# Reordering the first six steps of the last decoder block: the second half's query and key products, the coarse products and the first half's additions in new places

## The chip, the cores and the metric

One Trainium2 chip, eight cores, one program on all of them. The time is that of the slowest core in microseconds, from launch to the end of its work; the median of the runs counts. Each core does a share of the same work: four cores to each of two sequences of 1024 rows. The engines are named as in the profile: PE (TensorE, matrix products), PEld (its weight loads), DVE (VectorE), ACT (ScalarE), POOL (GpSimd), SP (SyncE, which here issues the DMAs).

## The reference

A layer norm feeds two branches whose results are added to the input: a small attention branch with a gated recurrence, and four decoder layers. Each decoder layer does this, for 1024 rows of 128 numbers, 16 query heads and 4 key/value heads of 64:

```python
h = rms(x) ; q, k, v = h @ wq, h @ wk, h @ wv
q = q * cos + rot_half(q) * sin ; k = k * cos + rot_half(k) * sin
attn = softmax(q @ k.T / 8 + causal) ; x = clip(x + (attn @ v) @ wo)
h = rms(x) ; gate = top-2 of softmax(h @ wr), over 8 experts
x = clip(x + sum_e gate_e * (silu(h @ wg[e]) * (h @ wu[e])) @ wd[e])
```

The change is in the fourth and last decoder layer, in its attention.

## The kernel before, in words

**Layers.** Every core holds all 1024 rows of its sequence for three decoder layers (`layer_block`, run three times). In the last one it needs only its own 256 rows, so `last_block` computes queries for those alone, and keys and values for all. The 256 own rows are two tiles, the first from the first half of the sequence (whose keys reach to key 512), the second from the second half (1024 keys).

**Groups and steps.** The own queries make four groups: group 0 and 1 are the first tile with the first and second set of heads, groups 2 and 3 the second tile. A group's scores are computed 128 keys at a time; that is a step. Groups 0 and 1 have three steps each (0 to 2, 3 to 5), groups 2 and 3 seven each (6 to 12, 13 to 19). The last step of a group takes two key tiles at once. In a step, PE computes the scores into one pair of PSUM banks in three split-precision terms and a fourth that subtracts a row maximum (`score`, line 1709), ACT takes exponentials (line 1607), DVE masks the four diagonal forms (`mask`, line 1412), and two steps later PE multiplies with the values (`mix`, line 1729) while DVE and POOL each add half of the exponentials to a running sum (`add`, lines 1426 and 1534). At a group's end PE sums that over the partitions (`denominators`, line 1673), ACT takes the reciprocal by logarithm and exponential (lines 654 and 656), ACT copies the mixed heads out of PSUM (`take`, line 1590), and POOL multiplies the two (`store`, line 1541). The score pair is single, so score s waits for exponential s-1.

**Beside the steps** stand units that prepare groups 2 and 3:

- `own_norm` 1 and `norm` (lines 783, 794) transpose the normalised rows of the second half, which DVE makes at line 464; ACT copies them out (lines 665, 662);
- `own_query` 2 and 3 and `key` (1, 0) and (1, 1) (lines 789, 743) project them. ACT copies the result to `raw` (line 641), SP issues four DMAs that swap its halves (line 419), DVE multiplies by the cosine (`cosines`, 474), POOL by the sine and adds (`sines`, 481 and 484), ACT rounds to the high part (`high`, 500), DVE subtracts for the low part (`low`, 512);
- `value` (1, 0) and (1, 1) (line 750), copied by ACT (647);
- `own_coarse` (line 776): an approximate score of 128 queries against 512 keys, two banks each, of which DVE takes row maxima. Group 2 (named `NEXT + 2`) has four against the first 512 keys (part 0, `TENSOR_REDUCE`, line 559) and four against the second (part 1, `CUSTOM_DVE_ANT_0`, line 561); likewise group 3. `maxima` (line 831) transposes them, ACT negates them (680), and SP issues two DMAs that lay them as a row (`shift_row`, 432); the fourth term of the group's first score waits for it;
- `own_branch` (line 1662), a product for the small attention branch that DVE adds (line 1464, `s_joined`), and `own_rows` (1666).

**What sets the order.** Each engine runs its own list in order; semaphores join them. The tables above `last_block` (lines 1288 to 1304) say at which step each engine reaches which unit: `OWN_BESIDE[(s, x)]` for PE, in four slots x of step s, and through `own_units(s)` for ACT and POOL; `OWN_MIXES`, `OWN_MASKS` and `OWN_ADDS` for steps 5 to 7, where the plain lag of two steps does not hold; `OWN_COSINES_AT`, `OWN_SINES_AT`, `OWN_HIGHS_AT` for the rotation, numbered 0 to 3 in the order own_query 2, key (1, 0), own_query 3, key (1, 1). `own_banks` deals five PSUM banks out in turn, in the order of the units, and `released` makes a product wait until the engine that read the bank's last content is done: for `denominators` that is ACT's logarithm (`s_logden`), for `own_branch` DVE's addition (`s_joined`). SP walks the units in order; after the third rotation it issues the loads of `wo`, `ln2`, `wr` and of four experts.

On ACT, a step is: the exponential, then the copies of the units, then `high`, then `maxima`, then `take`:

```python
exponentials(s)
for unit in own_units(s):
    if unit[0] in ("own_norm", "norm", "own_query", "key", "value", "denominators"):
        unit_at(*unit)
for r in OWN_HIGHS_AT.get(s, ()):
    high(act, m, plan, r)
```

## Time and profile before

| what | value |
|---|---|
| median of 3 runs | 1384.3 us (1380.35 to 1384.98) |
| profiled execution, its own time | 1382.96 us |
| its span on the slowest core (core 2) | 1381.2 us |
| spans of the other cores | 1371.2 to 1379.2 us |
| PE busy | 1235.8 us, 89% of the span |
| DVE, POOL, ACT busy | 936.9, 704.0, 637.0 us |
| mean granted clock of PE, core 2 | 0.954 |
| last block begins, on core 2 | 1257.2 us into the span |

All times below are microseconds from the start of the span of core 2. A timeline row is start, duration, engine, line, operation, what is written from what is read, and the count of merged instructions; the bracket, where there is one, is how long the engine had been idle before it and what ended that. A merged row's duration runs from the first start to the last end. A matmul in fp32 shows as several records.

### The profile page before, as it was taken

The numbers are of one execution on the slowest core, as the hardware profiler recorded it, in microseconds if no ns is written. First come the engines' busy times: TensorE is split into PE (matmuls) and PEld (weight loads), VectorE is DVE, ScalarE is ACT, GpSimd is POOL, SyncE is SP. The second block draws the span as 40 slices with busy tenths as digits, with TensorE's granted clock in tenths as the row PEclk, the third lists the DMA queues.
The fourth block names the chain that finished last, engine by engine and source line by source line (L and its number), as shares of the span: only waits on it lengthen the run. The fifth ranks groups of instructions, "written<-read, shape, count | busy, mean of one in ns | idle before, by whom it ended". The sixth has DMA issues, their size and how long they took to land. (4 is left out here: it accounts for less than half of the span.)

```text
span 1381.2 us, 22563 instructions; the slowest of 8 cores (1371.2 to 1381.2 us)
## 1 busy us (share of the span) xinstructions
PE 1235.8 (89%) x7678; PEld 733.8 (53%) x7678; DVE 936.9 (68%) x2023; ACT 637.0 (46%) x884; POOL 704.0 (51%) x724
## 2 busy tenths in 40 slices
PE   6988989998989979899989899898999998898777
PEld 3444445544458754455444687544544446775336
DVE  5966577699735586767996265767579854665854
ACT  5486555354434425454544344254445443434332
POOL 1023575576643346755656434376557564352461
PEclk9997999999999999999999999999999999999887
DMA  4011300000002322000000023210000000321101
GB/s 131 1 47 27 93 24 9 24 9 17 24 1 70 86 62 62 23 17 17 17 9 24 12 69 96 74 39 12 17 17 17 9 24 24 118 66 41 53 1 50
DMA packets 56960, 52.89 MB, mean 38 GB/s; under 512 B 10992, under 2 KB 45968, under 8 KB 56848
## 3 DMA queue, kind: packets, MB, share of 16 engines
q1 hardware_dynamic: 56848, 51.45, 13.7%
q8 instruction: 63, 1.03, 0.3%
q14 instruction: 49, 0.40, 0.1%
HBM read 33.12 MB, written 0.13 MB: 24 GB/s over the span
## 5 line engine op out<-in xcount | busy, mean ns | idle before, releaser
L1113 ACT ACTIVATE probs<-banks 128x768 f32<-128x768 f32 (+1 forms) x192 | 186.2, 970 | 214.7 <-PE banks L1183 199.1
L913 DVE TENSOR_TENSOR prob_sum<-prob_sum,probs 128x384 f32<-128x384 f32 (+1 forms) x192 | 193.1, 1006 | 61.4 <-POOL probs L1029 42.0
L1041 POOL TENSOR_TENSOR prob_sum<-prob_sum,probs 128x384 f32<-128x384 f32 (+1 forms) x192 | 223.8, 1166 | 5.1 <-POOL prob_sum L1041 4.9
L1203 PE MATMUL banks<-probs,values 128*64 128x512 f32 (+3 forms) x960 | 190.7, 495 | 0.0
L530 DVE TENSOR_REDUCE earlier<-banks 128x1 f32<-128x512 f32 x192 | 123.2, 682 | 67.2 <-PE banks L764 67.1
L1048 POOL TENSOR_TENSOR mixed<-mixed,recip 128x512 f32<-128x512 f32 x48 | 62.6, 1305 | 175.0 <-ACT recip L656 175.0
L1183 PE MATMUL banks<-qh,kh 64*128 64x512 f32 (+2 forms) x576 | 116.1, 416 | 34.4 <-ACT probs L1113 22.6
L764 PE MATMUL banks<-kh,qh 64*128 64x512 f32 (+3 forms) x576 | 125.5, 400 | 23.2 <-DVE maxima L532 17.4
L1029 POOL TENSOR_SCALAR_AFFINE_SELECT probs<-probs 128x256 f32<-128x256 f32 x168 | 87.2, 532 | 86.9 <-ACT probs L1113 83.0
L532 DVE CUSTOM_DVE_ANT_0 unused<-banks,causal 128x128 bf16<-128x128 f32 (+1 forms) x192 | 86.1, 485 | 64.4 <-PE banks L764 61.2
L1183 PEld LDWEIGHTS banks<-qh,kh 64*128 64x128 f32 x576 | 54.5, 188 | 133.4 <-issue 57.8
L481 POOL TENSOR_TENSOR swapped<-swapped,sin 128x512 f32<-128x512 f32 x64 | 89.1, 1391 | 65.2 <-DMA swapped<-raw 41.4
L957 DVE TENSOR_TENSOR probs<-banks,prob_sum 128x1024 f32<-128x1024 f32 x48 | 58.7, 1222 | 90.6 <-ACT prob_sum L1138 58.8
L764 PEld LDWEIGHTS banks<-kh,qh 64*128 64x128 f32 x576 | 62.4, 192 | 100.6 <-issue 61.2
L532 DVE CUSTOM_DVE_ANT_0 unused<-banks,causal,earlier 128x128 bf16<-128x128 f32 (+1 forms) x192 | 97.5, 544 | 25.6 <-PE banks L764 23.9
L1256 PE MATMUL banks<-wd,probs 128*128 128x128 f32 x768 | 95.3, 277 | 8.1 <-DVE x L965 8.1
L1256 PEld LDWEIGHTS banks<-wd,probs 128*128 128x128 f32 x768 | 92.3, 192 | 18.3 <-issue 16.0
L484 POOL TENSOR_TENSOR rotated<-rotated,swapped 128x512 f32<-128x512 f32 x68 | 93.5, 1374 | 16.1 <-DVE rotated L474 11.2
L1183 PE MATMUL banks<-shift_row,one 64*128 64x512 f32 (+2 forms) x576 | 97.8, 353 | 0.0
L1183 PE MATMUL banks<-ql,kh 64*128 64x512 f32 (+2 forms) x576 | 97.7, 352 | 0.0
L1183 PE MATMUL banks<-qh,kl 64*128 64x512 f32 (+2 forms) x576 | 97.6, 352 | 0.0
L1138 ACT ACTIVATE prob_sum<-banks 128x1024 f32<-128x1024 f32 x48 | 49.2, 1026 | 104.1 <-PE banks L1223 104.0
(273 smaller groups left out, 2410.0 us busy)
## 6 DMA issues: line engine op xcount, KB each, us to landing
swapped<-raw SPq DMA_DIRECT2D x272, 64.0 KB, 2.0
wgu<-in_wg_dram SPq DMA_DIRECT2D x56, 128.0 KB, 2.2
wgu<-in_wu_dram SPq DMA_DIRECT2D x56, 128.0 KB, 2.3
wd<-in_wd_dram SPq DMA_DIRECT2D x56, 128.0 KB, 2.4
wq<-in_wq_pairs_dram SPq DMA_DIRECT2D x4, 512.0 KB, 3.7
wo<-in_wo_pairs_dram SPq DMA_DIRECT2D x4, 512.0 KB, 3.8
shift_row<-maxrow SPq DMA_DIRECT2D x104, 2.0 KB
mixed<-in_x_dram SPq DMA_DIRECT2D x2, 256.0 KB, 3.5
```

Source lines behind the costliest of these rows:

```text
L481: pool.tensor_tensor(to, to, rope_tables(m, plan.ropes[r])[1], ALU.mult).then_inc(m.s_sin, 1)
L484: pool.tensor_tensor(m.rotated[r % ROPES][:, :], m.rotated[r % ROPES][:, :], to, ALU.add).then_inc(m.s_rotated, 1)
L530: dve.reduce_max(m.earlier[:, i, qb:qb + 1], bank[:, 0:HALF], AX.X).then_inc(m.s_max, 1)
L532: dve.tensor_tensor_reduce(out=m.unused[i][:, 0:keys], in0=bank[:, 0:keys], in1=m.causal[:, HALF - keys:HALF], scale=1.0, scalar=m.earlier ...
L764: mm = pe.matmul(m.bank[plan.banks[n][i]][:, 0:keys], m.qh[q_slot(h)][rows, qb * P:(qb + 1) * P], m.kh[k_slot(kh)][gp][rows, 0:keys], star ...
L913: dve.tensor_tensor(to, to, m.probs[s % PROBS][:, 0, column:column + HALF - q0], ALU.add).then_inc(m.s_add_v, 1)
L1029: pool.affine_select(out=part, in_=part, compare_op=ALU.is_ge, fill=0.0, base=0, pattern=[[0, 2], [1, P]], channel_multiplier=-1).then_inc ...
L1041: pool.tensor_tensor(to, to, m.probs[s % PROBS][:, 1, column:column + HALF - q0], ALU.add).then_inc(m.s_add_p, 1)
L1113: act.activation(to[:, :, q0:HALF], scores.rearrange("p (i q) -> p i q", i=2)[:, :, q0:HALF], ACT.Exp, scale=1.0 / math.sqrt(HD)).then_inc ...
L1183: mm = pe.matmul(scores[:, i * HALF + column:i * HALF + column + HALF - q0], stationary[rows, keys], moving[rows, q0:HALF], start=(x == 0 ...
L1203: mm = pe.matmul(heads[i * HD:(i + 1) * HD, q0:HALF], m.values[k_slot(kh)][:, (kt + x) % 4, g * HD:(g + 1) * HD], probs[:, i, column:colum ...
L1256: mm = pe.matmul(m.down_bank[:, tt * C:(tt + 1) * C], m.act_in[i % 2][:, f * HALF + tt * P:f * HALF + (tt + 1) * P], m.wd[:, i % WRING, f, ...
```

## The change

Only the order of the work in steps 0 to 7 of `last_block` changes; nothing is computed differently, and no instruction is added or removed.

- own_norm 1, norm, own_query 2 and key (1, 0) all stand in step 0, behind the first score; own_query 3 in step 1.
- The eight coarse products of group 2 stand two a step in steps 2 to 5 instead of all in step 5, with key (1, 1) and the two value units between them in steps 2 to 4. `maxima` of group 2 stands in slot 0 of step 5, ahead of the mixes of steps 3, 4 and 5, `denominators` 0 and the first two coarse products of group 3.
- own_branch moves from step 0 to step 6, and DVE's addition of it from step 1 to step 6.
- On DVE the additions of steps 1, 2, 4 and 5 move behind the maxima of their step, and the first two `low` move up to slot 0 of step 5; the cosines stand in steps 1, 2 and 5. On POOL, which gets a table of its own (`OWN_ADDS_BESIDE`), the additions move to steps 4 and 5, and the sines to steps 1, 2, 3 and 5.
- On ACT, `high` stands ahead of the units' copies in each step, in steps 2, 3, 5 and 6, and `take` 1 in step 6 instead of 7.

```diff
--- before.py
+++ after.py
@@ -1285,23 +1285,25 @@
 OWN_FIRST = [OWN_SEQUENCE.index((g, 0)) for g in range(len(OWN_GROUPS))] + [OWN_STEPS]
 OWN_SPLIT_STEPS, OWN_SPLIT_AFTER = (OWN_FIRST[3] + 2, OWN_FIRST[3] + 4), (OWN_FIRST[3], 0, OWN_STEPS)
 
-OWN_MIXES = {5: (3, 4, 5), 6: (), 7: ()}
-OWN_MASKS = {5: ((4,), (5,), ()), 6: ()}
-OWN_ADDS = {5: ((3,), (4,), (5,)), 6: (), 7: ()}
-OWN_TAKES = {4: 0, 7: 1, OWN_FIRST[3] + 1: 2, OWN_STEPS + 1: 3}
-
-OWN_BESIDE = {(0, 0): (("own_branch",),), (1, 0): (("own_norm", 1), ("norm", 1, 0)), (2, 0): (("own_query", 2), ("key", 1, 0)),
-              (3, 0): (("own_query", 3), ("key", 1, 1)), (4, 0): (("value", 1, 0), ("value", 1, 1)),
-              (5, 0): (("own_coarse", NEXT + 2, 0, 0), ("own_coarse", NEXT + 2, 1, 0)),
-              (5, 1): (("own_coarse", NEXT + 2, 2, 0), ("own_coarse", NEXT + 2, 3, 0), ("denominators", 0)),
-              (5, 2): tuple(("own_coarse", NEXT + 2, j, 1) for j in range(REP)) + (("maxima", NEXT + 2),),
-              (5, 3): (("own_coarse", NEXT + 3, 0, 0), ("own_coarse", NEXT + 3, 1, 0)),
-              (6, 0): (("denominators", 1), ("own_coarse", NEXT + 3, 2, 0), ("own_coarse", NEXT + 3, 3, 0)), (7, 0): (("own_coarse", NEXT + 3, 0, 1), ("own_rows",)),
-              (8, 0): (("own_coarse", NEXT + 3, 1, 1),), (9, 0): (("own_coarse", NEXT + 3, 2, 1), ("own_output", 0)),
-              (10, 0): (("own_coarse", NEXT + 3, 3, 1),), (11, 0): (("maxima", NEXT + 3),), (15, 0): (("denominators", 2),)}
+OWN_MIXES = {4: ((2,),), 5: ((), (3,), (4,), (5,)), 6: (), 7: ()}
+OWN_MASKS = {5: ((4,), (5,)), 6: ()}
+OWN_ADDS = {2: (), 3: ((1,),), 4: ((), (2,)), 5: ((), (), (4,), (5,)), 6: (), 7: ()}
+OWN_ADDS_BESIDE = {2: (), 3: (), 4: (1,), 5: (2, 4, 5), 6: (), 7: ()}
+OWN_TAKES = {4: 0, 6: 1, OWN_FIRST[3] + 1: 2, OWN_STEPS + 1: 3}
+
+OWN_BESIDE = {(0, 0): (("own_norm", 1), ("norm", 1, 0), ("own_query", 2), ("key", 1, 0)), (1, 0): (("own_query", 3),),
+              (2, 0): (("value", 1, 0), ("own_coarse", NEXT + 2, 0, 0), ("own_coarse", NEXT + 2, 1, 0)),
+              (3, 0): (("key", 1, 1), ("own_coarse", NEXT + 2, 2, 0), ("own_coarse", NEXT + 2, 3, 0)),
+              (4, 0): (("value", 1, 1), ("own_coarse", NEXT + 2, 0, 1), ("own_coarse", NEXT + 2, 1, 1)),
+              (5, 0): (("own_coarse", NEXT + 2, 2, 1), ("own_coarse", NEXT + 2, 3, 1), ("maxima", NEXT + 2)),
+              (5, 2): (("denominators", 0),), (5, 3): (("own_coarse", NEXT + 3, 0, 0), ("own_coarse", NEXT + 3, 1, 0)),
+              (6, 0): (("denominators", 1), ("own_branch",), ("own_coarse", NEXT + 3, 2, 0), ("own_coarse", NEXT + 3, 3, 0)),
+              (7, 0): (("own_coarse", NEXT + 3, 0, 1), ("own_rows",)), (8, 0): (("own_coarse", NEXT + 3, 1, 1),),
+              (9, 0): (("own_coarse", NEXT + 3, 2, 1), ("own_output", 0)), (10, 0): (("own_coarse", NEXT + 3, 3, 1),),
+              (11, 0): (("maxima", NEXT + 3),), (15, 0): (("denominators", 2),)}
+OWN_COSINES_AT, OWN_SINES_AT, OWN_LOWS_AT = {1: (0, 1), 2: (2,), 5: (3,)}, {1: (0,), 2: (1,), 3: (2,), 5: (3,)}, {5: (0, 1), 7: (2, 3)}
+OWN_HIGHS_AT = {2: (0,), 3: (1,), 5: (2,), 6: (3,)}
 OWN_END = (("denominators", 3), ("own_output", 1), ("own_turn",), ("own_router",))
-OWN_COSINES_AT, OWN_SINES_AT = {3: (0, 1), 4: (2,), 5: (3,)}, {3: (0,), 4: (1,), 5: (2, 3)}
-OWN_HIGHS_AT = {4: (0,), 5: (1, 2), 6: (3,)}
 
 
 def own_units(s):
@@ -1447,25 +1449,25 @@
                     for k in adds[x] if x < len(adds) else ():
                         if k >= 0:
                             add(k)
-                    if x == 3 and s == 5:
-
-                        low(dve, m, plan, 0)
-                        low(dve, m, plan, 1)
-                        for r in OWN_COSINES_AT[s]:
-                            cosines(dve, m, plan, r)
                     for unit in OWN_BESIDE.get((s, x), ()):
                         if unit[0] == "own_coarse":
                             own_maxima(dve, m, plan, place[unit])
+                    if s == 5 and x == 0:
+
+                        for r in OWN_LOWS_AT[s]:
+                            low(dve, m, plan, r)
+                        for r in OWN_COSINES_AT[s]:
+                            cosines(dve, m, plan, r)
                 if s != 5:
+                    for r in OWN_LOWS_AT.get(s, ()):
+                        low(dve, m, plan, r)
                     for r in OWN_COSINES_AT.get(s, ()):
                         cosines(dve, m, plan, r)
-                if s == 1:
+                if s == 6:
                     dve.wait_ge(m.s_unit, place["own_branch",] + 1)
                     dve.tensor_tensor(m.own_sum[:, :, :], bank_of(("own_branch",))[:, 0:OWN].rearrange("p (t c) -> p t c", c=C), m.own_sum[:, :, :],
                                       ALU.add).then_inc(m.s_joined, 1)
                 if s == 7:
-                    low(dve, m, plan, 2)
-                    low(dve, m, plan, 3)
                     dve.wait_ge(m.s_unit, place["own_rows",] + 1)
                     dve.tensor_copy(m.own_x[:, :, :], bank_of(("own_rows",))[:, 0:OWN].rearrange("p (t c) -> p t c", c=C)).then_inc(m.s_own, 1)
                 if s == 10:
@@ -1555,10 +1557,9 @@
                 pool.tensor_tensor(m.w_lo[slot][:, :], m.wgu[:, w, :], m.w_hi[slot][:, :].bitcast(F32), ALU.subtract).then_inc(m.s_w_lo, 1)
 
             for s in range(steps + ADD_LAG):
-                for adds in OWN_ADDS.get(s, ((s - ADD_LAG,),)):
-                    for k in adds:
-                        if k >= 0:
-                            add(k)
+                for k in OWN_ADDS_BESIDE.get(s, (s - ADD_LAG,)):
+                    if k >= 0:
+                        add(k)
                 for unit in own_units(s):
                     if unit[0] == "denominators":
                         store(unit[1])
@@ -1611,13 +1612,10 @@
             for s in range(steps + MIX_LAG):
                 if s < steps:
                     exponentials(s)
-                for unit in own_units(s):
-                    if unit[0] in ("own_norm", "norm", "own_query", "key", "value", "denominators"):
-                        unit_at(*unit)
                 for r in OWN_HIGHS_AT.get(s, ()):
                     high(act, m, plan, r)
                 for unit in own_units(s):
-                    if unit[0] == "maxima":
+                    if unit[0] in ("own_norm", "norm", "own_query", "key", "value", "maxima", "denominators"):
                         unit_at(*unit)
                 if s in OWN_TAKES:
                     take(OWN_TAKES[s])
@@ -1733,10 +1731,11 @@
             for s in range(steps + MIX_LAG):
                 if s < steps:
                     score(s)
-                mixes = OWN_MIXES.get(s, (s - MIX_LAG,))
+                mixes = OWN_MIXES.get(s, ((s - MIX_LAG,),))
                 for x in range(4):
-                    if x < len(mixes) and mixes[x] >= 0:
-                        mix(mixes[x])
+                    for k in mixes[x] if x < len(mixes) else ():
+                        if k >= 0:
+                            mix(k)
                     for unit in OWN_BESIDE.get((s, x), ()):
                         unit_at(unit)
             for unit in OWN_END:
```

## Rows read from the trace of the kernel before

**Rows 1.** DVE timeline from 1255 to 1305 us.
```profile
1259.21 0.69 DVE L464 TENSOR_TENSOR square<-x,stat 128x512 f32<-128x512 f32 x1 [0.60 <-ACT stat L458]
...
1272.36 1.47 DVE L1412 TENSOR_TENSOR probs<-probs,own_mask 128x256 f32<-128x256 f32 x1 [1.30 <-ACT probs L1607]
1277.53 2.48 DVE L559 TENSOR_REDUCE earlier<-banks 128x1 f32<-128x512 f32 x4 [3.71 <-PE banks L776]
...
1280.53 0.55 DVE L1426 TENSOR_TENSOR prob_sum<-prob_sum,probs 128x384 f32<-128x384 f32 x1
...
1283.40 1.96 DVE L1426 TENSOR_TENSOR prob_sum<-prob_sum,probs 128x256 f32<-128x256 f32 x2
1285.28 0.74 DVE L561 CUSTOM_DVE_ANT_0 unused<-banks,causal,earlier 128x512 bf16<-128x512 f32 x1
...
1291.34 0.69 DVE L512 TENSOR_TENSOR ql<-rotated,qh 128x512 fp32r<-128x512 f32 x1
```
**Rows 2.** Chain of work that ended last: start, duration, what.
```profile
1292.95 1.63 DMA shift_row<-maxrow
```
**Rows 3.** PE timeline from 1255 to 1305 us.
```profile
1261.05 1.08 PE L783 MATMUL banks<-own_pick,square 128*128 128x32 f32 x8
...
1264.68 1.16 PE L789 MATMUL banks<-own_hT,wq 128*128 128x128 f32 x8
...
1275.98 1.08 PE L1729 MATMUL banks<-prob_sum,values 128*64 128x512 f32 x4 [0.63 <-ACT mixed L1590]
1276.99 0.73 PE L776 MATMUL banks<-kh,qh 64*128 64x512 f32 x4
...
1280.07 1.08 PE L1673 MATMUL banks<-prob_sum,ones 128*64 128x512 f32 x4
...
1291.57 0.37 PE L831 MATMUL banks<-ident,maxima 128*8 128x128 f32 x1 [3.12 <-DVE maxima L561]
...
1295.34 1.97 PE L1673 MATMUL banks<-prob_sum,ones 128*64 128x512 f32 x4
...
1297.82 0.39 PE L1709 MATMUL banks<-qh,kh 64*128 64x512 f32 x2
...
1300.19 0.50 PE L1709 MATMUL banks<-qh,kh 64*128 64x512 f32 x2
```
**Rows 4.** POOL timeline from 1255 to 1305 us.
```profile
1270.45 1.75 POOL L481 TENSOR_TENSOR swapped<-swapped,mixed 128x512 f32<-128x512 f32 x1 [4.07 <-DMA swapped<-raw]
1272.28 1.27 POOL L484 TENSOR_TENSOR rotated<-rotated,swapped 128x512 f32<-128x512 f32 x1
...
1282.53 1.27 POOL L1541 TENSOR_TENSOR mixed<-mixed,recip 128x512 f32<-128x512 f32 x1 [0.33 <-ACT recip L656]
```
**Rows 5.** ACT timeline from 1255 to 1305 us.
```profile
1262.17 0.37 ACT L665 ACTIVATE own_hT<-banks,ln 128x128 f32<-128x128 f32 x1 [0.19 <-PE banks L783]
...
1265.88 0.59 ACT L641 COPY raw<-banks 128x512 f32<-128x512 f32 x1 [1.07 <-PE banks L789]
...
1274.72 0.62 ACT L500 CAST qh<-rotated 128x512 fp32r<-128x512 f32 x1
...
1281.20 0.60 ACT L654 ACTIVATE recip<-banks 128x512 f32<-128x512 f32 x1 [4.44 <-PE banks L1673]
...
1297.36 0.60 ACT L654 ACTIVATE recip<-banks 128x512 f32<-128x512 f32 x1 [0.88 <-PE banks L1673]
...
1299.04 1.02 ACT L1607 ACTIVATE probs<-banks 128x1024 f32<-128x1024 f32 x1
```
**Rows 6.** SP's queue: the first three swaps of halves.
```profile
1266.49 7.52 SPq L419 DMA_DIRECT2D swapped<-raw  x12
```
**Rows 7.** Windows, core 2: busy time (instructions) of PE, PEld, DVE, ACT, POOL; PE clock, DMA share, GB/s.
```profile
1284.00:1292.00 8.00, 2.47 (x8) 0.86 (x6) 7.53 (x20) 0.64 (x2) 3.70 (x3) 0.68 0.11 28
1292.00:1296.00 4.00, 3.75 (x14) 1.82 (x16) 3.62 (x7) 0.79 (x2) 1.27 (x1) 0.50 0.00 1
1296.00:1300.00 4.00, 3.72 (x34) 1.60 (x30) 2.21 (x4) 3.09 (x6) 0.00 (x0) 0.85 0.00 0
```
## The prediction

> **What bounds the kernel now.** The change touches some 40 us of a span of 1381 us, so the place has to be read, not the averages. I read the DVE timeline of the block's start first. From 1277.53 DVE works through the sixteen row maxima of group 2 with masks and additions between them and never pauses until 1291.4: eight reductions of 0.6 us, then eight of part 1, of which two take 1.57 us (from 1285.28 to the transposition at 1291.57, a quarter each of 6.29 us) [rows 1, 3]. Behind the last one stand the transposition, ACT's negation and the two DMAs of the shift row, which the chain of waits contains [rows 2]; the fourth term of group 2's first score follows, and denominators 1 only at 1295.34 [rows 3]. PE is busy for 2.5 of the 8 us from 1284 to 1292 [rows 7]. So group 2 starts when DVE is done with its maxima, and DVE starts when the first high part of a rotated query exists. That one came late: POOL was waiting for the swapped halves [rows 4], ACT had copies ahead of the rounding [rows 5].
>
> The reader is to see two more things. After the maxima, the next mark is exponential 7, at 1299.04 [rows 5], 7.47 us behind the transposition; from score 8 on (1300.19 [rows 3]) the order of both kernels is the same, so whatever shift score 8 has, the end has, since nothing later is tied to a clock of its own. And in the idle stretch PE's granted clock falls to half [rows 7]. The question is therefore one sum: where does score 8 land.
>
> **First part: DVE's maxima start earlier.** Own_norm 1 needs DVE's normalised rows, done at 1259.21 + 0.69 = 1259.9 [rows 1]. It goes there at once, not at 1261.05 [rows 3]. ACT's copy comes 1.12 later and takes 0.37 (1261.05 to 1262.17) [rows 3, 5], so own_query 2 starts near 1261.5, not 1264.68. Its raw copy starts 1.20 behind the product and takes 0.59 (1264.68, 1265.88) [rows 3, 5]: done at 1263.3, 3.2 us earlier. The price is that score 1 stands behind four units, at 1263.4 for 1260.1. That costs nothing on this path, because DVE's list is set by the coarse products, and PE reaches the place of the first of them with 2 us to spare. SP issues twelve swap DMAs, 0.63 us each (7.52/12) [rows 6]; POOL found the first four landed at 1270.45, 4.0 behind the raw copy [rows 4], so now at 1267.3. The fifteen loads behind the third swap and the fourth swap slide forward with it and are done before the shift row wants SP. POOL's two operations of 1.27 each end at 1269.85, ACT is idle and rounds in 0.62, and the coarse product follows at 1270.5; DVE starts 0.54 behind a coarse product (1276.99, 1277.53) [rows 1, 3]. **First reduction at 1271.1 instead of 1277.5: 6.4 us gained.** Those 2 us, in which PE waits for high 0, are the cover of everything that the reordering adds on PE before it.
>
> **Second part: DVE's list up to the transposition.** Now it holds eight reductions (4.8), two masks of 256 columns and one of 512, additions 1 and 2, one cosine product, and eight part-1 operations (6.3). At undisturbed durations, 0.47 for an addition of 384 columns (1280.53 to 1281.00), 0.35 to 0.6 for the others, that is 14.1. But DVE's operations on two SBUF operands wait for POOL: the mask at 1272.36 took 1.47 where its 256 columns need 0.35, until POOL's operation begun at 1272.28 was over [rows 1, 4]; the two additions at 1283.40 took 1.96 for 0.75 [rows 1]. Before, POOL had mostly idle time in this stretch; now sines 1 and 2 and additions 1 and 2 run exactly here, so cosine 2, mask 2, addition 1 and mask 3 meet them. I take one whole wait (1.27) and two short ones of 0.25: 15.9. The bounds are 14.1 with no wait and 17.4 with a whole one more and part of another. So the transposition stands at 1271.1 + 15.9 = 1287.0, for 1291.57: **4.6 us gained so far** (bounds 3.1 and 6.4). The Trainium skill (GPSIMD Engine Reference, 1. Specifications) says that GpSimd's SBUF interfaces are shared with VectorE and contended by instructions with two SBUF inputs; the rows above agree, and a sum without that rule would be the 14.1.
>
> **Third part: from the transposition to exponential 7.** Here the change adds a wait. Mixes 3, 4 and 5 and denominators 0 stand behind the transposition now, before they lay in DVE's shadow. The list that decides is not PE's but this: mix 3, mix 4, denominators 0, ACT's logarithm and exponential, POOL's store 0, POOL's sines 3 (queued behind that store), ACT's high 3, and then, queued behind high 3, ACT's logarithm of denominators 1. By the dealing of banks, coarse product (group 3, 3, part 0) gets the bank of denominators 1, and score 7 stands behind that product. Before, denominators 1 shared its bank with nothing near, and sines 3 stood hardly behind anything but its cosine.
> At full clock from the transposition: 0.25 and 1.0 for mix 3 (1275.98 to 1276.99) and 0.8 for mix 4 (three quarters of the columns) [rows 3], so denominators 0 starts at +2.05 and ACT at +3.2 (1280.07 to 1281.20); store 1.33 later (1281.20 to 1282.53), at +4.5 [rows 4, 5]. But store 0 stands behind additions 4 and 5 on POOL too, and those wait for mix 3 and for mask 5, which is behind two lows and a cosine of 0.6 each on DVE [rows 1]: with the turns that the two engines take I get +5.7. Then 1.25 for the store, 2.6 for the sines, 0.55 for high 3, 0.65 for the logarithm, 0.35 for the product, 1.22 from score 7 to exponential 7 (1297.82, 1299.04): +12.3.
> At half clock the mixes and denominators take twice as long: denominators 1 at half clock went 2.02 to its logarithm (1295.34, 1297.36) where 0 took 1.13 [rows 3, 5]. ACT then starts at +5.9, the store at +7.2, and exponential 7 is at +13.8. Which is it? PE fell to half clock in the stretch after 1284 with little work in it [rows 7], was busy again from 1291.57, still ran at half at 1295.34 (1.97 for what took 1.08), and had full clock back by 1297.82, where a score's term takes 0.39 [rows 3]. In the new order PE runs out of work near 1282 and stands for almost 5 us, so I take half clock.
> **Exponential 7 at 1287.0 + 13.8 = 1300.8, for 1299.04: 1.8 lost**, of 7.47 before and 13.8 now.
>
> **Fourth part: own_branch.** DVE adds it behind the maxima of coarse product 3; the first part-1 product of group 3 wants its bank and stands ahead of score 8. Two reductions of 0.6 and the addition end about 0.5 after score 7 does; own_rows follows. Score 8 comes 2.7 behind score 7, for 2.37 now: 0.35 lost. It could be nothing, if PE has the slack, or 1.0.
>
> **Sum:** -6.4 + 1.8 (15.9 for 14.1 us) + 6.3 + 0.35 = +2.1 us. The profiled execution took 1382.96, 1.3 under the median; it would be 1385.1, and the median 1384.3 + 2.1 = 1386.4. I say 1386. A difference of 0.3% is 4.15 us, about what a measurement of this kernel can tell from none, so this counts as no change.
>
> **Rivals.**
> *The gain carries through (0.2).* POOL is through with additions 4 and 5 early, or the clock stays up and PE's own list decides: 0.25, 1.0, 0.8, 0.9, 0.8, 0.7 and 1.2 to exponential 6 are +5.7, at 1292.7, 2.7 earlier than the old one, and exponential 7 keeps that. For it speaks that nothing on the path is longer than before in work, only in order; against it, that high 3 is queued behind store 0 and both are written in the list. 1381.6; with no waits between DVE and POOL as well, 1379.8.
> *The clock falls a second time (0.2).* This is the slower side. While score 7 waits for the bank, PE stands still again, for 2 to 3 us after 1297; before, it had the clock back by 1297.8, and a step takes 2.4 us from there, of which PE's products are most (1297.82 to 1300.19). It decides if the granted clock shows 0.5 behind 1300. Of the stretch at half clock before, some 5.6 us were busy (1291.57 to about 1297.2), worth 2.8 at full clock. A second one in a stretch full of work costs up to 5: 1386.4 + 2.8 to 5 = 1389 to 1391. The Trainium skill (TensorE: Matmul & The Clock Gate, HAM oscillation) tells of a kernel in which each wait for the next operand brings the half rate back and the price is paid anew; the rows of one idle stretch agree with it, and a second fall would be what that describes.
> *DVE gets no head start (0.08).* If the swaps land later than 4.0 behind the raw copy because own_query 2, key and own_query 3 now come within 3 us, the first part shrinks: each us there is a us in the end, to 1389 and more.
> *As summed (0.52).* Its own range is 1383.5 to 1389: the bounds of the second part (-1.8, +1.5) and of the clock (-1.5).
>
> **Numbers.** 1386, with 1380.5 to 1391 as the range: both rivals' ends but for their tails, and the spread of the three runs. Faster by over 0.3% (under 1380.1) needs the first rival with its extra: 0.12. Slower by over 0.3% (over 1388.5) is the second rival, some of the third and a tail of the sum: 0.27. The rest, 0.61, is within.
>
> **What would show it.** In the trace after, counted from score 0: the first `TENSOR_REDUCE` 13.9 us behind (20.3 before), the transposition 29.8 (34.4), PE idle ahead of it for over 4 us and clock 0.5 behind it, high 3 behind POOL's store 0, the last coarse product of step 6 waiting for ACT's `recip` of line 654, exponential 7 at 43.6 (41.85), score 8 at 45.1 (43.0). Wrong would be: high 3 done before denominators 1 is computed, no wait of line 776 on ACT in step 6, or a transposition later than 31.5.

## The result, and the profile after

The changed kernel took 1389.34 us in the median of 6 runs (1387.15 to 1394.32), the kernel before 1383.3 in as many: ratio 1.0048, 95% interval 1.0026 to 1.0070. Measured again (e9 below) the ratio was 1.0038 (1.0018 to 1.0057). It is slower by about 6 us, a little more than the 4.15 us that count as a difference; the interval is 3.6 to 9.7 us. The profiled execution took 1387.15 us, with a span of 1385.4 us on core 6, whose last block begins at 1257.45.

The DVE timeline of core 6, against [rows 1]:

```profile
1259.47 0.69 DVE L464 TENSOR_TENSOR square<-x,stat 128x512 f32<-128x512 f32 x1 [0.60 <-ACT stat L458]
...
1273.22 2.48 DVE L559 TENSOR_REDUCE earlier<-banks 128x1 f32<-128x512 f32 x4 [4.29 <-PE banks L776]
...
1276.87 1.63 DVE L1428 TENSOR_TENSOR prob_sum<-prob_sum,probs 128x384 f32<-128x384 f32 x1
...
1284.07 0.75 DVE L1428 TENSOR_TENSOR prob_sum<-prob_sum,probs 128x256 f32<-128x256 f32 x2
...
1287.98 0.69 DVE L512 TENSOR_TENSOR ql<-rotated,qh 128x512 fp32r<-128x512 f32 x1
```
The first reduction stands 15.8 us behind score 0 (1273.22 less 1257.45) where the kernel before had 20.3. The list of maxima, masks and additions behind it was shorter than forecast, 15.0 us to the transposition at 1288.21: of its operations on two SBUF operands only addition 1 waited a whole turn for POOL (1.63 for some 0.5), while additions 2 at 1284.07 ran undisturbed, at 0.75 for both.

PE, against [rows 3]:

```profile
1260.21 1.91 PE L783 MATMUL banks<-own_pick,square 128*128 128x32 f32 x8 [1.56 <-DVE square L464]
...
1262.83 1.92 PE L789 MATMUL banks<-own_hT,wq 128*128 128x128 f32 x8
...
1288.21 0.37 PE L831 MATMUL banks<-ident,maxima 128*8 128x128 f32 x1 [4.18 <-DVE maxima L561]
1288.52 1.97 PE L1727 MATMUL banks<-prob_sum,values 128*64 128x512 f32 x4
...
1291.56 1.92 PE L1671 MATMUL banks<-prob_sum,ones 128*64 128x512 f32 x4
...
1296.12 1.08 PE L1671 MATMUL banks<-prob_sum,ones 128*64 128x512 f32 x4
...
1299.92 0.50 PE L776 MATMUL banks<-kh,qh 64*128 64x512 f32 x1 [1.42 <-ACT recip L654]
...
1302.22 0.80 PE L776 MATMUL banks<-kh,qh 64*128 64x512 f32 x2 [0.81 <-DVE own_sum L1468]
...
1303.96 0.79 PE L1707 MATMUL banks<-qh,kh 64*128 64x512 f32 x2
```
Own_norm 1 takes 1.91 where it took 1.08, mix 3 takes 1.97 instead of 1.08, and denominators 0 1.92: three units at half clock that were at full clock before. Denominators 1, on the other hand, is at full clock (1.08, before 1.97). The idle time ahead of own_norm 1 is 1.56 us, ahead of the transposition 4.18, and two coarse products wait 1.42 and 0.81 us.

Windows of the same columns as [rows 7], cut where the clock changes:

```profile
1260.00:1267.00 7.00, 6.79 (x26) 5.29 (x28) 1.27 (x3) 2.50 (x5) 0.00 (x0) 0.51 0.05 12
1267.00:1287.00 20.00, 15.63 (x106) 9.15 (x102) 14.57 (x30) 9.13 (x14) 10.34 (x9) 1.00 0.57 155
1287.00:1294.00 7.00, 5.79 (x17) 2.01 (x19) 5.76 (x11) 0.74 (x2) 2.55 (x3) 0.53 0.01 3
1294.00:1301.00 7.00, 5.58 (x38) 3.20 (x34) 4.32 (x7) 3.99 (x7) 3.78 (x3) 0.98 0.00 1
1301.00:1308.00 7.00, 6.19 (x35) 2.50 (x34) 4.04 (x10) 2.05 (x3) 1.27 (x1) 0.51 0.00 0
```
The granted clock (third number from the end of a row) is at half, 1.2 GHz, in three stretches of 7 us: 1260 to 1267, 1287 to 1294 and 1301 to 1308. The kernel before had one in this part on core 2, from 1287.0 to 1297.2, in which PE was busy for 6.7 us; the prediction counted the 5.6 behind the transposition only. PE is busy for 18.8 of these 21 us.

POOL and ACT, against [rows 4, 5]:

```profile
1269.35 1.28 POOL L481 TENSOR_TENSOR swapped<-swapped,mixed 128x512 f32<-128x512 f32 x1 [29.73 <-DMA swapped<-raw]
...
1290.64 1.37 POOL L1536 TENSOR_TENSOR prob_sum<-prob_sum,probs 128x384 f32<-128x384 f32 x1 [9.86 <-PE banks L1727]
```
```profile
1264.78 0.58 ACT L641 COPY raw<-banks 128x512 f32<-128x512 f32 x1 [1.02 <-PE banks L789]
...
1293.52 0.60 ACT L654 ACTIVATE recip<-banks 128x512 f32<-128x512 f32 x1 [4.63 <-PE banks L1671]
...
1301.53 1.02 ACT L1608 ACTIVATE probs<-banks 128x1024 f32<-128x1024 f32 x1 [0.53 <-PE banks L1707]
```
POOL finds the swapped halves at 11.9 us behind score 0 (13.3 before, 1270.45 less 1257.19), 4.0 behind the end of the raw copy, as before. Addition 4 begins only when mix 3 is done, and exponential 7 stands at 44.1 us (41.85 before), 13.3 behind the transposition (7.5 before). The chain of waits of the changed kernel says through what (start, duration, what):

```profile
1294.86 1.29 POOL mixed L1543
1296.15 1.24 POOL swapped L481
...
1297.45 1.28 POOL rotated L484
...
1298.75 0.02 ACT kh L500
...
1299.28 0.60 ACT recip L654
...
1299.92 0.51 PE banks L776
...
1300.45 1.29 DVE earlier L559 x2
1301.74 0.34 DVE own_sum L1468
...
1302.22 0.80 PE banks L776 x2
```
This is the queue of the prediction's third part row by row: store 0, sines 3 in two operations, high 3, ACT's logarithm of denominators 1, the last coarse product of step 6, whose bank that logarithm frees. Behind it come DVE's two reductions, the addition of own_branch, and the coarse product of step 7 that waited for it.

For every core the same marks can be read off PE's and DVE's timelines. This table gives them in us from score 0, as the median over the eight cores, for all profiled executions; the last column but one is the time from score 0 to the end of the core's span, and the last says in how many cores the first reduction came later than 14 us.

| kernel | first reduction | transposition | score 7 | score 9 | end | late start |
|---|---|---|---|---|---|---|
| before | 20.3 | 34.4 | 40.6 | 45.5 | 123.4 | - |
| changed | 15.8 | 30.8 | 42.5 | 50.6 | 128.0 | 8 |
| changed, measured again (e9) | 15.8 | 30.8 | 42.5 | 50.6 | 128.7 | 8 |
| e1, own_branch at the start | 13.9 | 28.9 | 37.6 | 44.8 | 122.2 | 3 |
| e2, sines 3 first | 15.7 | 30.7 | 40.6 | 47.1 | 125.1 | 8 |
| e3, both (e11 again) | 15.2 (13.9) | 30.2 (28.9) | 38.7 (37.4) | 43.9 (42.5) | 121.3 (120.5) | 5 (3) |
| e4, gap filled | 15.8 | 30.8 | 40.6 | 47.9 | 125.6 | 8 |
| e5, own_branch early in step 6 | 15.7 | 30.7 | 40.5 | 47.0 | 125.0 | 8 |
| e6, start filled | 15.1 | 30.2 | 41.4 | 48.5 | 125.4 | 6 |
| e7, mixes ahead | 15.8 | 30.8 | 39.8 | 45.6 | 123.2 | 8 |
| e8, combined | 13.9 | 28.9 | 41.0 | 45.8 | 124.3 | 3 |
| e10, masks ahead too | 13.9 | 29.5 | 36.9 | 42.0 | 119.7 | 1 |

The reader is to see: the changed kernel is 3.6 us ahead at the transposition and 5.1 behind at score 9, and from score 9 to the end every kernel takes 77 to 79 us. The time is made between the transposition and score 9: 11.1 us before, 19.8 after. The median core loses 4.6 us to its end in these executions, e9's 5.3; what else the 6 us of the medians hold was not located.

### The profile page after: what moved, and what is told of

It reads as the page before. It is cut to its first block and busy times, and to the rows that moved or that the text cites. A ratio compares the mean times of both kernels' runs of the same rounds, so it can differ in the third digit from the quotient of the medians.

```text
span 1385.4 us, 22563 instructions; the slowest of 8 cores (1376.3 to 1385.4 us)
## 1 busy us (share of the span) xinstructions
PE 1239.3 (89%) x7678; PEld 735.4 (53%) x7678; DVE 934.3 (67%) x2023; ACT 636.4 (46%) x884; POOL 703.8 (51%) x724
## 3 DMA queue, kind: packets, MB, share of 16 engines
q1 hardware_dynamic: 56848, 51.45, 13.8%
## 5 line engine op out<-in xcount | busy, mean ns | idle before, releaser
L530 DVE TENSOR_REDUCE earlier<-banks 128x1 f32<-128x512 f32 x192 | 123.2, 682 | 64.5 <-PE banks L764 64.4
L1183 PE MATMUL banks<-qh,kh 64*128 64x512 f32 (+2 forms) x576 | 114.8, 412 | 34.4 <-ACT probs L1113 22.9
L481 POOL TENSOR_TENSOR swapped<-swapped,sin 128x512 f32<-128x512 f32 x64 | 88.4, 1381 | 68.4 <-DMA swapped<-raw 68.4
## 6 DMA issues: line engine op xcount, KB each, us to landing
wgu<-in_wg_dram SPq DMA_DIRECT2D x56, 128.0 KB, 2.2
wgu<-in_wu_dram SPq DMA_DIRECT2D x56, 128.0 KB, 2.3
wd<-in_wd_dram SPq DMA_DIRECT2D x56, 128.0 KB, 2.4
```

Source lines behind the costliest of these rows:

```text
L481: pool.tensor_tensor(to, to, rope_tables(m, plan.ropes[r])[1], ALU.mult).then_inc(m.s_sin, 1)
L530: dve.reduce_max(m.earlier[:, i, qb:qb + 1], bank[:, 0:HALF], AX.X).then_inc(m.s_max, 1)
L1183: mm = pe.matmul(scores[:, i * HALF + column:i * HALF + column + HALF - q0], stationary[rows, keys], moving[rows, q0:HALF], start=(x == 0 ...
```

## The experiments

Two theories stood against each other. The order theory: what stands in which queue behind the transposition (POOL's store and sines, ACT's rounding, the bank, DVE's addition of own_branch) costs the time. The clock theory: the idle stretches bring half clock, and that is most of it.

Every edit is against the changed kernel; the diffs show the lines that matter, and `...` marks what is left out. Each ratio is to the kernel before on the same chip: e1 to e8 ran on one chip, e9 to e11 on another. The intervals of e2, e4, e5 and e7 overlap that of the changed kernel in one of its two measurements, so the marks of the table carry the argument; each comes from one execution of eight cores.

**e1, own_branch back at the start.**

```diff
-OWN_BESIDE = {(0, 0): (("own_norm", 1), ...
+OWN_BESIDE = {(0, 0): (("own_branch",), ("own_norm", 1), ...
-              (6, 0): (("denominators", 1), ("own_branch",), ...
+              (6, 0): (("denominators", 1), ...
-                if s == 6:
+                if s == 0:
                     dve.wait_ge(m.s_unit, place["own_branch",] + 1)
```

> The changed kernel with one part undone: own_branch again first in step 0 (DVE adds it in step 0). Counted from score 0, the changed kernel had the first reduction at 15.8, the transposition at 30.8, score 7 at 42.5, score 8 at 46.5, and PE's clock fell three times in the last block, the first time ahead of own_norm 1. Order theory (queues behind the transposition decide): score 8 comes about 0.8 earlier behind score 7, because the wait for DVE's addition goes; the start may stay as it is; 1388 to 1389 us. Clock theory (each stretch in which PE stands still brings half clock, and that is most of the loss): the product fills the idle ahead of own_norm 1, the first fall goes, the first reduction comes at 13.9 to 14.5, and all behind it by 1 to 2 us; 1386 to 1387.5.

Measured: 1384.87 us, ratio to the kernel before 1.0000 (0.9983 to 1.0016). The whole loss is gone with this one part. In five cores the first reduction comes at 13.9 and the transposition at 28.9; in three the clock still fell at the start and they stand at 15.8 and 30.8 (two of these, 6 and 7, were granted 0.81 where the others had 1.00, over the whole block). But behind the transposition the gain is larger than both theories said: score 9 comes 15.9 us behind it, for 19.8. The reason is in the dealing of banks: with own_branch out of step 6, the coarse products there no longer reach the bank of denominators 1, so score 7 no longer waits for ACT. My expectation had missed that. The wait moved behind score 7: on core 3 the coarse product of step 7 waits 1.48 us for ACT's logarithm and score 8 another 0.90 for its exponential, so score 8 comes 4.8 us behind score 7 (4.0 in the changed kernel), against the order theory. Yet in the five cores the clock stays at 1.00 there and score 9 follows score 8 by 2.5 us (4.1 in the changed kernel).

**e2, sines 3 ahead of additions 4 and 5 and store 0 on POOL.**

```diff
-OWN_ADDS_BESIDE = {2: (), 3: (), 4: (1,), 5: (2, 4, 5), ...
+OWN_ADDS_BESIDE = {2: (), 3: (), 4: (1, 2), 5: (4, 5), ...
-... OWN_SINES_AT ... = ... {1: (0,), 2: (1,), 3: (2,), 5: (3,)}, ...
+... OWN_SINES_AT ... = ... {1: (0,), 2: (1,), 3: (2,)}, ...
+                if s == 5:
+                    sines(pool, m, plan, 3)
                 for k in OWN_ADDS_BESIDE.get(s, (s - ADD_LAG,)):
```

> The changed kernel with POOL's sines 3 ahead of its additions 4 and 5 and store 0 (addition 2 a step earlier). Order theory: high 3 is ready before denominators 1 is computed, ACT's logarithm of denominators 1 is no longer queued behind it, the last coarse product of step 6 loses its wait of 1.4 us, and score 7 comes 1.5 to 2 us earlier (about 41 from score 0); 1387 to 1387.5. Clock theory adds: with that idle gone the third stretch at half clock goes as well, worth 2 to 3 us more in steps 8 and 9; about 1385. If POOL's chain was not what held score 7, nothing moves: 1389.

Measured: 1385.78 us, ratio 1.0019 (0.9992 to 1.0046). Score 7 comes 1.9 us earlier, score 9 3.5. So POOL's queue held score 7. The third stretch at half clock is gone in all eight cores, as the clock theory has it, and score 9 follows score 8 by 2.5 us; that about doubled the price. PE still waits 1.5 us for the addition of own_branch there.

**e3, the edits of e1 and e2 together; e11, the same again.**

> Both edits of the two runs before it together. Order theory: their gains add, 2.5 to 3 us, 1386 to 1387. Clock theory: no half clock behind score 7 and none at the start, 1383 to 1385, about the time of the kernel before. Either way the mixes behind the transposition still run at half clock.

> The version with own_branch at the start and sines 3 ahead of additions 4 and 5, again and in more rounds, beside the changed kernel on the same chip. It gave a ratio of 0.9986 with 1 inside the interval. If it is faster than the kernel before: 0.9975 to 0.999; score 9 at 42.6 to 46.1, by whether the clock falls at the start, as before.

Measured: 1381.28 us, ratio 0.9986 (0.9966 to 1.0007), then 1381.67 and 0.9979 (0.9967 to 0.9991). The gains of e1 and e2 add up, beyond what both theories expected of e3. The interval of e3 holds 1; e11's does not: faster than the kernel before by 0.2%.

**e4, the gap ahead of the transposition filled with products.** Sixteen extra products go into the bank that the transposition overwrites:

```diff
+                if unit == ("maxima", NEXT + 2):
+                    free(n)
+                    for _ in range(16):
+                        pe.matmul(to[:, :], m.kh[0][0][0:HD, 0:P], m.qh[0][0:HD, :], start=True, stop=True)
```

> The changed kernel with 16 extra products (64 x 512, fp32r) written into the bank of the transposed maxima while PE waits for DVE there; the transposition overwrites them, so they add work in the gap and nothing else. Clock theory: PE keeps full clock over the gap, mixes 3 to 5, denominators 0 take 1.0 and 0.8 us instead of 1.9 and 1.5, and score 7 comes 1.4 to 2.5 us earlier; with the phase of the clock shifted the third fall may go too; 1385 to 1388. Order theory: POOL's additions 4 and 5 wait for mask 5 and store 0 behind them, so of the 2.7 us saved on PE only about 1.4 reach score 7; 1387.5 to 1388.5. If the clock does not matter here: 1389.

Measured: 1386.2 us, ratio 1.0003 (0.9985 to 1.0021), though work was added. PE on core 0, one of six cores in which the clock held (columns as before):

```profile
1281.46 4.00 PE L1656 MATMUL banks<-qh,kh 64*128 64x512 f32 x16 [0.17 <-DVE maxima L561]
1285.47 0.27 PE L831 MATMUL banks<-ident,maxima 128*8 128x128 f32 x1
1285.67 1.08 PE L1731 MATMUL banks<-prob_sum,values 128*64 128x512 f32 x4
```
The sixteen products fill 4.0 us, and mix 3 takes 1.08 again. The transposition stands where it stood (30.8), score 7 comes 1.9 us earlier, as the clock theory has it. In two cores (2 and 7) the clock fell within the filled gap all the same; there the transposition came at 31.7 to 31.9 and score 7 at 43.1. So half clock over the mixes costs 1.9 us at score 7. The 2.7 at score 9 hold more than that: the third stretch at half clock is still there, but in the six cores it lasts 3.4 us instead of 6.8.

**e5, own_branch in step 6, but ahead of denominators 1 and its addition ahead of the maxima.** This keeps the start as it is and takes away both waits behind own_branch's place:

```diff
-              (6, 0): (("denominators", 1), ("own_branch",), ...
+              (6, 0): (("own_branch",), ("denominators", 1), ...
+                if s == 6:
+                    dve.wait_ge(m.s_unit, place["own_branch",] + 1)
+                    dve.tensor_tensor(m.own_sum[:, :, :], ...
                 masks = OWN_MASKS.get(s, ((s - 1,),))
...
-                if s == 6:
-                    dve.wait_ge(m.s_unit, place["own_branch",] + 1)
-                    dve.tensor_tensor(m.own_sum[:, :, :], ...
```

> The changed kernel with own_branch still in step 6, but ahead of denominators 1 on PE and with DVE's addition ahead of the step's maxima. The dealing of banks then gives the last coarse product of step 6 another bank than that of denominators 1. The start stays as in the changed kernel (first reduction 15.8, transposition 30.8). Bank theory: the waits of score 7 on ACT's logarithm and of the first part-1 product on DVE's addition are what own_branch's new place cost behind the transposition; score 7 stands 6.7 behind... the transposition's 30.8 plus 8.7 = 39.5 (42.5 in the changed kernel), score 9 at about 47, as in the run with own_branch at the start less its 2 us at the start; 1385 to 1386.5. Rival: only the fall of the clock at the start counted there, then score 9 stays at 50 and the time at 1388 to 1389.

Measured: 1385.86 us, ratio 1.0005 (0.9988 to 1.0022). PE on core 2:

```profile
1298.33 0.73 PE L776 MATMUL banks<-kh,qh 64*128 64x512 f32 x4
1298.89 0.40 PE L1707 MATMUL banks<-qh,kh 64*128 64x512 f32 x2
...
1300.85 0.50 PE L776 MATMUL banks<-kh,qh 64*128 64x512 f32 x2 [0.87 <-ACT recip L654]
```
Score 7 follows the coarse products without a wait (1298.33, 1298.89). The queue then meets the next unit: the coarse product of step 7, which gets the bank of denominators 1 now, waits 0.87 for ACT's logarithm. Score 7 stands 1.9 us earlier than in the changed kernel and score 9 3.6. Score 8 comes 4.0 behind score 7, as in the changed kernel, since the waits there are now 0.87 for the logarithm and 0.89 for an exponential; the third stretch at half clock is gone in seven of eight cores. So of the 5.8 us at score 9 that e1 saved, 3.6 were the wait ahead of score 7 (some 2.0) and the third fall (some 1.6), and some 2 were the start.

**e6, the start filled.** The two own_branch products are computed once more ahead of own_norm 1, which overwrites them:

```diff
+                if kind == "own_norm":
+                    pe.wait_ge(m.s_mixedT, 4 * 16)
+                    for t in range(OWN_TILES):
+                        pe.matmul(to[:, t * C:(t + 1) * C], m.mixedT[:, t * P:(t + 1) * P], m.w_branch_out[:, :], start=True, stop=True)
```

> The changed kernel with the two own_branch products computed once more ahead of own_norm 1, into its bank, which own_norm 1 then overwrites: work added in the idle at the block's start, nothing else moved, own_branch stays in step 6. Clock theory: in most cores the fall at the start goes, own_norm 1 takes 1.0 instead of 1.9, the first reduction comes at 13.9 and the transposition at 28.9; 1.9 us less, 1387 to 1387.5. If the start was late for another reason, the first reduction stays at 15.8 and the time at 1389.

Measured: its four runs lie between 1381 and 1438 us and give no ratio; only the trace is read. In two cores the first reduction came at 13.9, in two at 14.6, in four at 15.7 to 15.8. In all sixteen traces of cores of the changed kernel it was 15.7 to 15.8. So the late start is the clock's doing, and a product of 0.7 us there helps in part of the cores only.

The granted clock, core by core, says in which. In the changed kernel it falls 2.1 to 2.7 us behind score 0 in eleven of the sixteen cores, in the idle that own_branch left. In the other five it falls at 0.0 to 0.4, while score 0 is computed, behind an idle of some 2.6 us that every version has ahead of score 0. In the kernel before and in e1, e3, e8, e10 and e11, which have own_branch there, no fall at the start begins later than 0.9 behind score 0: the late cores of these versions had lost their clock before the place that own_branch fills could matter. Of the cores of e6, 1 and 5 did not fall at the start, core 4 fell at 1.7 and the others by 0.3. So own_branch's place holds off the fall behind it (but for that one core) and cannot hold off the one at score 0; why that one comes in some cores only stays open.

**e7, mixes 3 and 4 and denominators 0 ahead of the transposition.**

```diff
-OWN_MIXES = {4: ((2,),), 5: ((), (3,), (4,), (5,)), ...
+OWN_MIXES = {4: ((2,),), 5: ((), (3, 4), (5,)), ...
-  ("own_coarse", NEXT + 2, 3, 1), ("maxima", NEXT + 2)),
-              (5, 2): (("denominators", 0),),
+  ("own_coarse", NEXT + 2, 3, 1)),
+              (5, 1): (("denominators", 0), ("maxima", NEXT + 2)),
```

> The changed kernel with mixes 3 and 4 and denominators 0 ahead of the maxima's transposition on PE instead of behind it (mix 5 stays behind, with its mask). Order theory: 2.7 us of PE's list (5 at half clock) move into the gap in which PE waits for DVE, denominators 0 are done before the transposition, store 0 and addition 4 no longer hold sines 3; score 6 comes 3.5 behind the transposition (6.8 in the changed kernel), score 7 at 37 to 39 from score 0 (42.5); 1384 to 1386. Clock theory: the gap is shorter and the clock may hold in some cores, 1383 to 1385. If neither PE's list nor POOL's matter, 1389.

Measured: 1383.85 us, ratio 1.0008 (0.9984 to 1.0032). Score 6 comes 4.8 us behind the transposition and not 3.5, so score 7 is at 39.8, past the forecast 37 to 39, but 2.7 us earlier than in the changed kernel; score 9 is at 45.6, 5.0 earlier. What the change had put behind the transposition was worth about as much as own_branch's place. The edit also shortens PE's idle ahead of the transposition from 4.18 to 1.28 us and lets mix 4 run at full clock, so it does not separate order from clock.

**e8, all at once; and what it ran into.** e1 and e7 together, with POOL in the order addition 4, store 0, sines 3, addition 5, and DVE's cosine 3 between its two lows.

```diff
-OWN_ADDS_BESIDE = {2: (), 3: (), 4: (1,), 5: (2, 4, 5), ...
+OWN_ADDS_BESIDE = {2: (), 3: (), 4: (1, 2), 5: (4,), ...
+                        low(dve, m, plan, 0)
+                        cosines(dve, m, plan, 3)
+                        low(dve, m, plan, 1)
                 for r in OWN_SINES_AT.get(s, ()):
                     sines(pool, m, plan, r)
+                if s == 5:
+                    add(5)
```

> All that the earlier runs point to at once: own_branch at the start, mixes 3 and 4 and denominators 0 ahead of the transposition, and on POOL addition 4, store 0, sines 3 and then addition 5 (DVE's cosine 3 between its two lows). Order theory: first reduction 13.9 to 15.8, transposition 28.9 to 30.8, score 7 6.7 behind it at 36 to 37.5 (40.6 in the kernel before), score 9 at 40.8 to 42.3 (45.45); 4 us under the kernel before, 1380 to 1381. Clock theory: much the same, a little less if falls at the start remain. If the gains do not add, it stays at the 1381 to 1383 of the run with two edits.

Measured: 1384.3 us, ratio 1.0002 (0.9985 to 1.0019). The transposition is at 28.9 and score 7 only at 41.0. DVE and then POOL, on core 4:

```profile
1283.99 1.56 DVE L474 TENSOR_TENSOR rotated<-raw,cos 128x512 f32<-128x512 f32 x1
1285.48 1.75 DVE L512 TENSOR_TENSOR kl<-rotated,kh 128x512 fp32r<-128x512 f32 x1
1287.15 1.75 DVE L1414 TENSOR_TENSOR probs<-probs,own_mask 128x512 f32<-128x512 f32 x1
```
```profile
1283.53 1.48 POOL L1542 TENSOR_TENSOR mixed<-mixed,recip 128x512 f32<-128x512 f32 x1 [2.08 <-ACT recip L656]
1284.97 1.71 POOL L481 TENSOR_TENSOR swapped<-swapped,sin 128x512 f32<-128x512 f32 x1
1286.76 1.59 POOL L484 TENSOR_TENSOR rotated<-rotated,swapped 128x512 f32<-128x512 f32 x1
```
Cosine 3, low 1 and mask 5 take 1.56, 1.75 and 1.75 us for 0.69 each. POOL's store and sines run beside them and are stretched as well: each operation's time holds the wait for the end of the other engine's, turn by turn. The ends of the rows show it: DVE's come 0.54 to 0.55 us behind POOL's (1285.55, 1287.23 and 1288.90 behind 1285.01, 1286.68 and 1288.35), and POOL's 1.1 behind DVE's. Mask 5 is done at 1288.9, 5.5 us behind the transposition, and PE had waited 5.25 for it. This is the wait that the prediction priced in its second part, met in another place. Score 7 at 41.0 misses the forecast 36 to 37.5, and the time the 1380 to 1381.

**e10, masks 4 and 5 ahead of the last maxima.** DVE masks early, so mixes 3, 4 and 5 and denominators 0 all stand ahead of the transposition; lows, additions and then cosine 3 behind it; high 3 and take 1 behind denominators 1, as in the kernel before; own_branch at the start.

```diff
-OWN_MASKS = {5: ((4,), (5,)), 6: ()}
+OWN_MASKS = {5: ((4, 5),), 6: ()}
-OWN_MIXES = {4: ((2,),), 5: ((), (3,), (4,), (5,)), ...
+OWN_MIXES = {4: ((2,),), 5: ((), (3, 4), (5,)), ...
-OWN_ADDS = {..., 5: ((), (), (4,), (5,)), ...
+OWN_ADDS = {..., 5: ((), (4,), (5,)), ...
-OWN_ADDS_BESIDE = {2: (), 3: (), 4: (1,), 5: (2, 4, 5), ...
+OWN_ADDS_BESIDE = {2: (), 3: (), 4: (1, 2), 5: (4, 5), ...
-OWN_TAKES = {4: 0, 6: 1, ...
+OWN_TAKES = {4: 0, 7: 1, ...
+              (5, 1): (("denominators", 0),), (5, 2): (("maxima", NEXT + 2),), (5, 3): ...
```

> A version that takes what the runs showed: own_branch at the start; masks 4 and 5 both ahead of the last maxima on DVE, so that mixes 3, 4 and 5 and denominators 0 all stand ahead of the transposition on PE; DVE's lows behind the maxima with POOL at rest, then its additions, then cosine 3; high 3 and take 1 behind denominators 1 on ACT as in the kernel before. Order theory: transposition 0.6 later (29.5, or 31.4 where the clock falls at the start), score 7 6.0 to 6.3 behind it at 35.5 to 37.7, score 9 4.9 later, 40.4 to 42.6 (45.45 before): 3 to 5 us under the kernel before, ratio 0.9965 to 0.998. In the combined version before it, DVE's operations behind the transposition took turns with POOL's store and sines and mask 5 came 5.7 behind it instead of 2.4; if that was not the cause, score 6 stays 8 behind the transposition.

Measured: 1378.56 us, ratio 0.9978 (0.9955 to 1.0000), against 1383.16 for the kernel before and 1388.68 for the changed one on the same chip; the interval just reaches 1. PE on core 2:

```profile
1283.82 0.82 PE L1731 MATMUL banks<-probs,values 128*64 128x256 f32 x8
1285.87 0.27 PE L831 MATMUL banks<-ident,maxima 128*8 128x128 f32 x1 [1.24 <-DVE maxima L561]
...
1288.91 0.50 PE L1711 MATMUL banks<-qh,kh 64*128 64x512 f32 x2 [2.10 <-DVE kl L512]
```
Mix 5 ends ahead of the transposition, with 1.24 us of idle between them instead of 4.18. Score 7 comes 7.4 behind the transposition, a us more than forecast: score 6 (the last row) waits for the two lows, which take 1.54 and 1.75 us in turns with POOL's store 0 and the first operation of sines 3. In seven of eight cores the first reduction is at 13.9. The clock is at half for 3.4 us behind the transposition, where the kernel before had some 10, so order and clock both have a part in the gain. The median core is 3.7 us faster from score 0 to the end than in the kernel before, and 9 us faster than in the changed one (e9).

**e9, the changed kernel again.**

> The changed kernel once more, unedited, on the chip of the experiments, so that their ratios have a foot. If its cost holds here: ratio to the kernel before 1.003 to 1.006, transposition at 30.8 and score 9 at 49 to 51 from score 0. If the chip makes the difference and not the edits: 1.000 to 1.002.

Measured: 1388.68 us, ratio 1.0038 (1.0018 to 1.0057), the same marks. The cost belongs to the edits and not to the chip. One core shows what the third fall costs. In core 7 the coarse products waited as in the others, for ACT's logarithm and for the addition of own_branch, but the clock stayed at 1.00:

```profile
1290.11 0.49 PE L776 MATMUL banks<-kh,qh 64*128 64x512 f32 x1 [1.89 <-ACT recip L654]
...
1292.40 0.50 PE L776 MATMUL banks<-kh,qh 64*128 64x512 f32 x2 [0.88 <-DVE own_sum L1468]
...
1295.89 0.42 PE L1707 MATMUL banks<-qh,kh 64*128 64x512 f32 x2
```
The last row is score 9. Core 7 went from score 7 (1290.11) to score 9 in 5.8 us. Six of the other cores, with some 7 us at half clock, took 8.1 to 8.3; core 0, with the waits of core 7 and 3.4 us at half clock, took 7.3. So the fall costs some 2.4 us where it lasts 7 us, and such waits bring it in nearly every core, not in every one.

## Why the prediction was right or wrong

The forecast was 1386, no change, from a sum of +2.1 us; measured were 1389.3, slower by 0.48% or 6.0 us. That is just past the 1383.5 to 1389 of the case as summed. The second fall of the clock, a rival with 0.2 and 1389 to 1391, is what the trace shows. By its steps:

- *First part, 6.4 us gained at the first reduction:* 4.6 measured. This step failed. It left PE's clock out. Moving own_branch away left PE idle for 1.56 us behind score 0, at the block's start, and own_norm 1, norm, own_query 2 and key (1, 0) all ran at half clock, now in front of everything; the raw copy ended 7.9 us behind score 0 and not 6.1, score 1 came at 8.9 and not at 6.2. Own_branch was taken for a product that moves at no cost to where it leaves. e1 shows it undone in five cores, e6 in two fully and two in part. In five of the sixteen cores the fall began with score 0, where own_branch's place would not have helped.
- *Second part, 15.9 us of DVE's list:* 15.0. The mechanism was right and its size too large: one whole wait for POOL, and no short ones. The Trainium skill's rule (GPSIMD Engine Reference, 1. Specifications) on interfaces shared by operations with two SBUF inputs agrees with the 1.63 us here and with the 1.56 to 1.75 us of e8. Together the two parts gave a transposition at 30.8 for 29.8.
- *Third part, the queue from mix 3 to exponential 7 at 13.8 us, at half clock:* 13.3, in the named order, shown by the chain and by e2 (POOL), e7 (PE's mixes, with the clock) and e4 (the clock over them, 1.9 us). One link did not bind: additions 4 and 5 were done at 1293.4, and store 0 at 1294.86 had waited 1.42 us for ACT.
- *Fourth part, own_branch, 0.35 us:* the mechanism was right and the size far too small. The wait for DVE's addition was 0.8, and score 8 came 4.0 us behind score 7, where 2.7 were forecast. Behind this wait and the one on ACT before it (1.42) the clock was at half from 1301 to 1308, and score 7 to score 9 took 8.3 us for 4.9; core 7 of e9 has both waits and no fall, and took 5.8. e5, which takes away the wait ahead of score 7 and the fall in seven cores, has 3.6 us less at score 9.
- *The sum:* +2.1 at score 8 against 3.5 on core 6: 1.0 more from the first two parts, 0.5 less from the third, 0.9 more from the fourth. At score 9 it is 5.3, behind the point at which I said the order of both kernels was the same. It is; the clock was not.
- *The rival with the second fall* was priced at 2.8 to 5 us on top. It had the place right, the idle behind 1297, and the cause as far as the runs show it; there were three stretches in all, since the start had one of its own. Its price was too high, some 2.4 us by e9. That its 1389 was met is in part luck, for the late start, which it did not have, added 1.0 us. That a wait brings the half rate back and the price is paid anew is what the Trainium skill (TensorE: Matmul & The Clock Gate, HAM oscillation) tells. The three stretches of the windows agree with it; the five cores of e1 and core 7 of e9, in which such waits brought no fall, show that not every wait does it.
- *The other rivals* did not come true: the swaps landed 4.0 us behind the raw copy as assumed, and the queue of the third part did bind.

What would have been needed is a look at what PE has to do between two waits in every stretch that the change thins out. In the kernel before, PE ran mixes 3 to 5 and denominators 0 while DVE worked through its maxima, so they cost nothing; behind the transposition they do.

## What to carry to other kernels

Work on a waiting PE is not only hidden, it can also hold its clock (e1, e4): before moving a "free" product out of an idle stretch, sum what stays there, and price what follows it at half rate. When a critical operation is brought forward, the units that used to lie in its shadow should go ahead of it and not behind it, together with the small operations of the other engines that release them (here two masks of 0.35 and 0.6 us). And read the queues to their end: the part that cost most here, own_branch, did so by turning a bank over to a unit behind it and by an addition behind two reductions, neither of which is visible in the moved product's own 0.7 us.

## What the runs showed of the hardware

That 16 products over 64 partitions keep PE's clock at full in six cores, and not in two of the same execution (e4), was not expected. Nor was it that the start of one block is late in eight, three, five or one of eight cores, by the kernel (changed, e1, e3, e10), with first reductions at 13.9 or at 15.7 to 15.9 and, over all runs, only four cores between, in which the half clock lasted 3.4 us instead of 6.8 or more. In the versions with own_branch at the start the late cores are those whose clock had fallen by 0.9 us behind score 0; why it falls in these and not in the others stays open. Idle time alone does not decide: 1.42 and 0.81 us were followed by half clock (changed, core 6), 1.48 and 0.90 (e1, core 3) and 1.89 and 0.88 (e9, core 7) were not. The turns that DVE and POOL take were known from the rows of before; that they stretch both engines' operations to 1.5 to 1.75 us for as long as both lists last, and so move a mask of 0.6 us by 3, was larger than I had priced.
